# Deeper buffering in four stages of a two-layer kernel, and a fused compare-and-count

## The diff under test

Five edits. (1) The value buffer of layer 1's attention has four slots instead of two, filled and awaited in groups of two chunks. (2) Both attentions of layer 0 rotate three PSUM banks for scores instead of two. (3) The bisection makes 24 steps instead of 28, and the count is accumulated by the compare instruction, where a reduction did it. (4) The four causal mask tiles are no longer resident constants; they are loaded into SBUF at the start of the masked attention. (5) The input is staged through four buffers instead of two.

```diff
-    vbuf = ctx.sbuf("l1a_vbuf", [128, 2 * 1024], BF16, sc_b)
+    vbuf = ctx.sbuf("l1a_vbuf", [128, 4 * 1024], BF16, sc_b)
...
-                for ch in range(64):
-                    if ch >= 2:
-                        s_av.wait(e, ch - 1)
-                    s_vl[ch % 2].inc(e.dma_start(
-                        vbuf[:, (ch % 2) * 1024:(ch % 2 + 1) * 1024],
-                        vb_h.ap()[ch * 128:(ch + 1) * 128, :]), 16)
+                for grp in range(32):
+                    if grp >= 2:
+                        s_av.wait(e, 2 * (grp - 1))
+                    for c4 in range(2):
+                        ch = grp * 2 + c4
+                        s_vl[grp % 2].inc(e.dma_start(
+                            vbuf[:, ((grp % 2) * 2 + c4) * 1024:
+                                 ((grp % 2) * 2 + c4 + 1) * 1024],
+                            vb_h.ap()[ch * 128:(ch + 1) * 128, :]), 16)
...
-                    s_vl[ch % 2].wait(e, 16 * (ch // 2 + 1))
+                for grp in range(32):
+                    s_vl[grp % 2].wait(e, 16 * 2 * (grp // 2 + 1))
...
-            psc = [ctx.psum(f"l0a_psc{sq}{j}", [128, 512], F32, sc_a) for j in range(2)]
+            psc = [ctx.psum(f"l0a_psc{sq}{j}", [128, 512], F32, sc_a) for j in range(3)]
...
-                            if kk >= 2:
-                                s_ex.wait(e, kk - 1)
+                            if kk >= 3:
+                                s_ex.wait(e, kk - 2)
                             s_sc.inc(e.matmul(
-                                psc[kk % 2][:, :],
+                                psc[kk % 3][:, :],
...
-                for it in range(28):
+                for it in range(24):
...
                     vf.inc(e.tensor_scalar(cmp[:, :], rsc[:, :], bis[:, 2:3], None,
-                                           OP.is_gt), 1); v += 1
-                    vf.wait(e, v)
-                    vf.inc(e.reduce_sum(bis[:, 3:4], cmp[:, :], axis=AX.X), 1); v += 1
+                                           OP.is_gt, OP.add, accum_out=bis[:, 3:4]), 1); v += 1
...
-            psc = [ctx.psum(f"l0f_psc{sq}{j}", [128, 512], F32, sc_a) for j in range(2)]
+            psc = [ctx.psum(f"l0f_psc{sq}{j}", [128, 512], F32, sc_a) for j in range(3)]
...
+                for ci in range(4):
+                    s_cl.inc(e.dma_start(causb[:, ci * 512:(ci + 1) * 512],
+                                         ctx.cdram[f"caus{ci}"].ap()), 16)
...
-                                ctx.cb[f"caus{dd}"][:, :], OP.mult), 1)
+                                causb[:, dd * 512:(dd + 1) * 512], OP.mult), 1)
...
-    stage = ctx.sbuf("stage", [128, 2 * 1024], F32, sc_ph0)
+    stage = ctx.sbuf("stage", [128, 4 * 1024], F32, sc_ph0)
```

More of the change, by code:

```diff
@@ L842, in _ @@
                 prime(e, s_vl, s_av)
-                for ch in range(64):
-                    s_vl[ch % 2].wait(e, 16 * (ch // 2 + 1))
[L845 to L851, removed]
+                for grp in range(32):
+                    s_vl[grp % 2].wait(e, 16 * 2 * (grp // 2 + 1))
+                    for c4 in range(2):
+                        ch = grp * 2 + c4
+                        for oc in range(8):
+                            ins = e.matmul(
+                                po[oc][:, :],
+                                vbuf[:, ((grp % 2) * 2 + c4) * 1024 + oc * 128:
+                                     ((grp % 2) * 2 + c4) * 1024 + (oc + 1) * 128],
+                                gT[:, ch * 512:(ch + 1) * 512],
+                                start=(ch == 0), stop=(ch == 63))
+                        s_av.inc(ins, 1)
             @blk.scalar
@@ L1147, in _ @@
                     s_ex.inc(e.activation(ptb[:, nt * 512:(nt + 1) * 512],
-                                          psc[kk % 2][:, :], AF.Exp), 1)
+                                          psc[kk % 3][:, :], AF.Exp), 1)
             @blk.vector
@@ L1410, in _ @@
                     s_mm.inc(ins, 1)
-                vf.wait(e, 6 + 28 * 12 + 2)
+                vf.wait(e, 6 + 24 * 11 + 2)
                 for i in range(16):
@@ L1419, in _ @@
                 prime(e, s_go, vf)
-                vf.wait(e, 6 + 28 * 12 + 3)
+                vf.wait(e, 6 + 24 * 11 + 3)
                 s_go.inc(e.dma_start(gm_h.ap()[sq, 0], gmb[:, :]), 16)
@@ L1612, in emit_l0_ffn @@
         rstage = ctx.sbuf(f"l0f_rstage{sq}", [1, 2 * 512], BF16, sc_a)
+        causb = ctx.sbuf(f"l0f_causb{sq}", [128, 4 * 512], BF16, sc_a)
         qs = ctx.sbuf(f"l0f_qs{sq}", [64, 2 * 2048], BF16, sc_a)
@@ L1630, in sc_count @@
                 return 40 * hh
+            s_cl = ctx.sem()
             @blk.sync
             def _(e):
-                prime(e, s_hl, s_av)
+                prime(e, s_hl, s_av, s_cl)
+                for ci in range(4):
+                    s_cl.inc(e.dma_start(causb[:, ci * 512:(ci + 1) * 512],
+                                         ctx.cdram[f"caus{ci}"].ap()), 16)
                 for hh in range(16):
@@ L1694, in _ @@
                             s_ex.inc(e.activation(ptb[:, nt * 512:(nt + 1) * 512],
-                                                  psc[kk % 2][:, :], AF.Exp,
+                                                  psc[kk % 3][:, :], AF.Exp,
                                                   scale=0.125), 1)
@@ L1701, in _ @@
                 prime(e, s_av, s_ae, s_rst, s_rod, s_ex, s_mk)
+                s_cl.wait(e, 64)
                 kk = 0
@@ L1877, in build_program @@
     for k, v in cdefs.items():
-        if k in ("seln", "self"):
+        if k in ("seln", "self", "caus0", "caus1", "caus2", "caus3"):
             continue
@@ L1885, in build_program @@
     sc_ph0 = contextlib.ExitStack()
-    stage = ctx.sbuf("stage", [128, 2 * 1024], F32, sc_ph0)
-    s_xd = [ctx.sem("xd0"), ctx.sem("xd1")]
+    stage = ctx.sbuf("stage", [128, 4 * 1024], F32, sc_ph0)
+    s_xd = [ctx.sem(f"xd{j}") for j in range(4)]
     s_xc = ctx.sem("xc")
@@ L1895, in _ @@
             for i in range(N_TILE):
[L1896 to L1899, removed]
+                if i >= 4:
+                    s_xc.wait(e, i - 3)
+                s_xd[i % 4].inc(e.dma_start(
+                    stage[:, (i % 4) * 1024:(i % 4 + 1) * 1024],
                     x_in.ap()[i * 128:(i + 1) * 128, :]), 16)
@@ L1904, in _ @@
             for k in cdefs:
-                if k in ("seln", "self"):
+                if k in ("seln", "self", "caus0", "caus1", "caus2", "caus3"):
                     continue
                 s_cd.inc(e.dma_start(ctx.cb[k][:, :], cdram[k].ap()), 16)
-            s_cd.wait(e, 16 * (ncst - 2))
+            s_cd.wait(e, 16 * (ncst - 6))
         @blk.vector
@@ L1912, in _ @@
             for i in range(N_TILE):
-                s_xd[i % 2].wait(e, 16 * (i // 2 + 1))
+                s_xd[i % 4].wait(e, 16 * (i // 4 + 1))
                 s_xc.inc(e.tensor_copy(
                     tile(xres, i),
-                    stage[:, (i % 2) * 1024:(i % 2 + 1) * 1024]), 1)
+                    stage[:, (i % 4) * 1024:(i % 4 + 1) * 1024]), 1)
     sc_ph0.close()
```

## The computation

```python
# layer 0 attention: 16 heads of 64, covariance scores
cov = jnp.einsum('bhsd,bhtd->bhst', qc, kc) / D
scores = cov + q_var[..., :, None] * k_var[..., None, :] / D
out = jnp.einsum('bhst,bhtd->bhsd', softmax(scores), v)  # then @ Wo
...
# layer 0 feed-forward: dense causal attention (8 heads of 64) plus a branch
# that does the same among the k = t/8 = 256 best tokens of each head
scores = jnp.einsum('bth,hn->bnt', X, router_w)
_, idx = jax.lax.top_k(scores, k)
...
# layer 1 attention: a bank of 8192 keys and values
scores = jnp.einsum('btd,nd->btn', q, k)
gated = gelu(scores / norm * sqrt_n)
return jnp.einsum('btn,no->bto', gated, v)
...
# layer 1 feed-forward: a complex linear map with unfolded tensor-train weights
```

## The kernel as it stood

| what | value |
|---|---|
| time, median of 2 runs | 11090.85 us (11082.04 to 11099.67) |
| profiled execution: time / span of the slowest core | 10954.18 / 10952.6 us |
| spans of the eight cores | 10864.6 to 10952.6 us |
| granted TensorE clock, mean per core | 0.751 to 0.758 |
| busy: PE, ACT, DVE, POOL | 61%, 33%, 21%, 10% |
| memory read / written | 524.16 / 118.49 MB |

### Its profile

One profiled execution on the slowest core, in us unless ns is written; L12 is line 12 of the kernel. 1 busy time (PEld: TensorE's weight loads), 2 busy tenths in 40 slices (PEclk: granted clock), 3 DMA queues, 4 the chain that ended last, 5 costly groups with the idle time before them and its releaser, 6 DMA issues. The chain is left out here.

```text
span 10952.6 us, 93426 instructions; the slowest of 8 cores (10864.6 to 10952.6 us)
## 1 busy us (share of the span) xinstructions
PE 6728.9 (61%) x25256; PEld 2544.6 (23%) x25256; DVE 2272.4 (21%) x5382; ACT 3611.0 (33%) x5986; POOL 1067.4 (10%) x2035
## 2 busy tenths in 40 slices
PE   3557775456777417884178850028787768776834
PEld 1122222112222103221032210013333323332311
DVE  2010002101000365333653331100001110111042
ACT  2325553433555403553135531001112211221145
POOL 1210000120000005000050004430000000000000
PEclk9677776677777658776587775559998989888966
DMA  2110000111000002110021104444333323332321
GB/s 88 32 44 15 12 15 18 27 33 43 15 12 12 18 27 73 21 21 18 24 76 21 21 18 157 156 149 118 105 100 95 95 83 112 93 89 82 106 62 62
DMA packets 513098, 648.90 MB, mean 59 GB/s; under 512 B 210592, under 2 KB 341920, under 8 KB 512320
## 3 DMA queue, kind: packets, MB, share of 16 engines
q1 hardware_dynamic: 438816, 540.23, 17.5%
q0 software_dynamic: 73792, 102.69, 3.0%
HBM read 524.16 MB, written 118.49 MB: 59 GB/s over the span
## 5 line engine op out<-in xcount | busy, mean ns | idle before, releaser
L1147 ACT ACTIVATE l0a_ptb<-l0a_psc 128x512 bf16<-128x512 f32 x2048 | 1112.3, 595 | 844.9 <-PE l0a_psc L1123 789.1
L1123 PE MATMUL l0a_psc<-l0a_qkt 65*128 65x512 bf16 x2048 | 898.1, 470 | 431.7 <-ACT l0a_ptb L1147 353.7
L846 PE MATMUL l1a_po<-l1a_gT,l1a_vbuf 128*128 128x512 bf16 x4096 | 971.4, 385 | 306.3 <-DMA l1a_vbuf<-l1a_vb 302.9
L765 PE MATMUL l1a_psc<-l1a_qT,l1a_ktb 128*128 128x512 bf16 x4096 | 959.1, 400 | 93.1 <-DVE l1a_qT L795 89.8
L1694 ACT ACTIVATE l0f_ptb<-l0f_psc 128x512 bf16<-128x512 f32 x1280 | 708.8, 595 | 542.5 <-PE l0f_psc L1663 489.6
L1663 PE MATMUL l0f_psc<-l0f_qs,l0f_ks 64*128 64x512 bf16 x1280 | 554.7, 460 | 277.8 <-ACT l0f_ptb L1694 193.0
L1133 PE MATMUL l0a_pav<-l0a_ptb,l0a_vab 128*65 128x512 bf16 x2048 | 716.4, 526 | 0.0
L846 PEld LDWEIGHTS l1a_po<-l1a_gT,l1a_vbuf 128*128 128x128 bf16 x4096 | 374.3, 98 | 903.6 <-issue 549.1
L765 PEld LDWEIGHTS l1a_psc<-l1a_qT,l1a_ktb 128*128 128x128 bf16 x4096 | 415.8, 102 | 635.2 <-issue 300.0
L806 ACT ACTIVATE l1a_gT<-l1a_psc 128x512 bf16<-128x512 f32 x512 | 305.7, 597 | 622.8 <-PE l1a_psc L765 622.7
L342 DVE COPY oring_l1a_o<-opta_l1a_o 128x512 bf16<-128x512 bf16 x32 | 13.6, 424 | 2307.1 <-PE opta_l1a_o L328 2307.1
(11 more groups left out here) (288 smaller groups left out, 6962.1 us busy)
## 6 DMA issues: line engine op xcount, KB each, us to landing
l1a_ktb<-l1a_kT SPq DMA_DIRECT2D x1024, 128.0 KB, 2.3
l1a_vbuf<-l1a_vb SPq DMA_DIRECT2D x512, 256.0 KB, 2.6
l1a_stg<-l1a_k SPq DMA_DIRECT2D x64, 512.0 KB, 3.8
l1a_stg<-l1a_v SPq DMA_DIRECT2D x64, 512.0 KB
l1a_gstg<-l1a_kb SPq DMA_DIRECT2D x128, 256.0 KB, 2.7
stage<-x SPq DMA_DIRECT2D x32, 512.0 KB, 4.3
l1a_kb<-l1a_kbb POOLq DMA_DIRECT2D x64, 256.0 KB, 5.1
l1a_kT<-l1a_ktst POOLq DMA_DIRECT2D x512, 32.0 KB, 1.7
```

The costliest lines, as they stand in the source:

```text
L765: ins = e.matmul(buf[:, :], ktb[:, (sc % 2) * 4096 + dc * 512 + nt * 128: (sc % 2) * 4096 + dc * 512 + (nt + 1) * 128], qT[:, dc * 512:(dc ...
L846: ins = e.matmul(po[oc][:, :], vbuf[:, (ch % 2) * 1024 + oc * 128:(ch % 2) * 1024 + (oc + 1) * 128], gT[:, ch * 512:(ch + 1) * 512], start ...
L1123: s_sc.inc(e.matmul(psc[kk % 2][:, :], qkt[:, (2 + h % 2) * 2048 + nt * 128: (2 + h % 2) * 2048 + (nt + 1) * 128], qkt[:, (h % 2) * 2048 + ...
L1147: s_ex.inc(e.activation(ptb[:, nt * 512:(nt + 1) * 512], psc[kk % 2][:, :], AF.Exp), 1)
```

## Forecast, written ahead of the run

Five barrier-separated places, bound by ScalarE and TensorE waits and VectorE's search, add their gains: 235 + 115 + 280 + 140 + 25 - 5 = 790 us, so 11091 becomes about 10300 us, range 10100 to 10550.

## Measured

Change in run time: -8.5%.

| | before | after |
|---|---|---|
| time, median | 11076.06 us (10 runs, 10894.24 to 11142.71) | 10249.85 us (11 runs, 10002.51 to 10377.52) |
| profiled execution: time / span | 10954.18 / 10952.6 us | 10009.34 / 10007.8 us |
| spans of the eight cores | 10864.6 to 10952.6 us | 9978.3 to 10007.8 us |
| granted TensorE clock, mean per core | 0.751 to 0.758 | 0.763 to 0.765 |

The ratio is 0.9146, 95% interval [0.9015, 0.9278]: faster by 8.5%. The medians lie above the profiled times because in many executions one die (four of the eight cores), or both, ran at a lower clock, and the ratio leaves those out. Even the longest execution after the change (10377.52 us) is 4.7% shorter than the shortest before it (10894.24 us).

The account below looks back on a forecast made before the run.

Parts of the forecast that it names:

- Gaps between the exponentials of layer 0's attention: Layer 0's attention: ScalarE's short bubbles, 0.34 us per pair of exponentials, 160 us in all; a third bank removes them.
- Value matmuls one exponential earlier: Layer 0's attention: a third bank lets the last scores, hence value matmuls, begin one exponential earlier, 128 x 0.6 = 77 us.
- The low clock in the value matmuls: Way to end unimproved: TensorE at its low clock through the value matmuls of 256 groups, about 700 us more at most.
- Masked attention: Layer 0's feed-forward part, 490 us of waiting: bubbles about 55 us, earlier value matmuls 58 us, taken as 115 us.
- The reloaded masks: Masked attention in layer 0's feed-forward part: loading the masks again costs about 5 us.
- Value chunks: Bank attention: two chunks of compute, 3.8 us, cover a pair in flight; 280 us of TensorE's 306 us idle time go.
- Threshold search: VectorE's search: reduction disappears into the compare, four iterations go; 353 us become 188 or, with slower compare, 237; taken 140 us.
- Input: Input load: four buffers, paced by about 2.6 us per tile, give perhaps 25 us.

## Looking back

### Why the prediction was right

The main cause of the 904 us gained (core 0: 10882.7 to 9978.3 us) is the third score bank in the two attentions of layer 0, with 289 + 212 = 501 us; it works because TensorE may run three scores ahead and not two. With three banks kept and only the run-ahead put back to two, those two stages took 296 and 212 us more, and the waits of the kernel before came back. Second is the value buffer: with its two slots put back alone, the bank's attention took 265 us more. The threshold search brought 112 us and the input load 28 us; these two were read from their stages and instructions and not tried alone. The direction and the named places were right; not all of the terms within them were. Point by point:

- **Gaps between the exponentials of layer 0's attention: right mechanism, sized too small.** The forecast took 160 us of listed gaps away and left each exponential its 0.59 us. What it missed: it counted ScalarE as held up only where the profile lists a gap. A lone exponential takes 0.595 us, but two that are both ready start 0.50 us apart: the old trace shows a pair in 1.09 us, not 1.19 us, and its train of eight in 4.73 us (0.60 us each) was four such pairs with unlisted gaps of about 0.13 us. In the group read, 16 exponentials took 10.49 us (the train of eight, 0.41 us of gap, then four pairs every 1.42 us) and now take 7.95 us. Of the 2.54 us, 1.43 us are listed gaps, about 0.4 us unlisted ones, and the rest, about 0.7 us, is the overlap that the seven joints between pairs did not have. The Trainium skill, "ScalarE: Activation LUTs", section "What ACT_TABLE_LOAD costs", says that back-to-back ACTIVATEs overlap by about 93 ns; the trace agrees, with 595 - 497 = 98 ns.
- **Value matmuls one exponential earlier (77 us): not found against the kernel before.** The last score is now issued with three exponentials left instead of two, but three take 1.49 us in the denser train, and two took 1.42 us with their gap. So the value matmuls begin 0.95 us before the train's end, where they began 0.90 us before it, and ScalarE's wait between groups did not shrink: it was 5.55 and 4.37 us in turn and is 644.9 / 126 = 5.1 us. The denser train made up for this term in the total: 235 us forecast, 289 us measured. The start does matter once the train is dense: with a fourth bank it came 0.50 us earlier and the stage took 100 us less, and with the start held back by a wait for one more exponential it came 0.22 us later and the stage took 70 us more. In both runs the value matmuls changed too, from 736.7 us busy to 699.8 and 778.2 us, so the start alone is worth 64 and 28 us.
- **The low clock in the value matmuls, feared as the way to gain nothing: small.** In layer 0's attention the sixteen value matmuls of a group took 4.95 or 6.13 us in turn before and take 4.6 to 6.3 us in the stretch read after; in all they are busy for 736.7 us instead of 716.4 us, 20 us more. In the masked attention they are busy for 445.7 us instead of 476.4 us. The forecast's "about 700 us at most" does not follow from its own "16 x 0.2 us for each of 256 groups", which makes 819 us; with the masked groups' mean of ten score tiles it is 128 x 26 x 0.2 = 666 us.
- **Masked attention: too small by half.** Forecast 110 us with the reload, measured 212 us. It was scaled from the same listed gaps and missed the same overlap: its exponentials' busy time fell by 68 us (708.8 to 640.8 us) beside 145 us of idle time. Holding the value matmuls back cost 31 us here, where the forecast had put 58 us on their earlier start. The reloaded masks, put at 5 us, cost nothing that shows: they landed within 2.3 to 3.5 us, and no instruction waited for them.
- **Value chunks: right mechanism, and a size that came out by luck.** Forecast 280 us out of 306 us of waiting, measured 273 us. A chunk landed 2.6 us after its issue while the other slot held about 1.9 us of work; with two chunks per group TensorE ran up to 144 matmuls without a gap where it had stopped 0.9 us after every 16. But of the wait only 225 us went. TensorE still waits for the first chunks of a block (4.4 us in the one read) and about 1 us now and then later, 76 us in all, which the forecast left out. The other 49 us are busy time: matmuls in runs of 16 take 0.24 us each, unbroken ones 0.221 us. The forecast had no term for that.
- **Threshold search: the slower of the two cases named.** Forecast 140 us, between 165 us (compare at 1.27 us) and 116 us (compare at 2.27 us); the counting compare takes 2.33 + 0.07 us, and the gain is 112 us.
- **Input: right.** 25 us forecast, 28 us measured; transfers went from 194 to 273 GB/s in this stage. Up to 3 us of it may belong to the masks, whose four loads of 128 KB no longer fall into this stage. The preparation of the bank, which the change doesn't touch, took 10 us more on core 0; in the run with the value matmuls held back it took as long as before (994 us), so this is not shown to come from the change.

The sum came out as 790 us against 904 us on core 0. That 10300 us lies so near the median of 10249.85 us is partly luck: the forecast set out from 11091 us, while the profiled executions went from 10954.18 to 10009.34 us, a gain of 945 us, and 10009.34 us lies below the lower end of its range, 10100 us.

### What to carry to other kernels

Read an engine's real rate from start to start, not from the length of one instruction: a pair that takes 1.09 us where one takes 0.595 us says that the engine wants the next input before it ends, and a train of eight that takes 4.73 us instead of 4.07 us says that it doesn't get it. Then count how far the producer may run ahead. With two buffers an exponential's end, the signal, the matmul and the signal back all lie in one round, and a pair came every 1.22 us or, with TensorE's matmuls slower, every 1.42 us instead of every 0.99 us. The third buffer takes them out, and it is the loosened wait that brings it, not the memory: with three banks and a run-ahead of two, all that the third bank had brought was gone. The same gap at regular distances is the sign to look for; the Trainium skill, "Perfetto Trace Analysis", section "Optimization Strategy", takes such consistent bubbles as a hint that buffers run out, and here the trace agrees, with 0.34 us after every second exponential and 0.9 us after every second chunk.

### What the runs showed of the hardware

- In a train of exponentials (128 x 512, f32 from PSUM to bf16) the recorded durations are 592 to 739 ns, median 642 ns (592 to 598 ns before the change), while one starts every 0.497 us: the record of one instruction includes time in which it overlaps its neighbour.
- A compare on 8 x 2048 elements takes 1.27 us; with the accumulated sum it takes 2.33 us plus 0.07 us for the read, about what the separate reduction took (2.27 us). Fusing saved the plain compare, not the reduction.
- With chunks that come late, TensorE loses more than the wait: 16 matmuls (128 x 512) between two waits took 3.75 to 3.92 us, 0.24 us each, and 144 without a wait 0.221 us each.
- A stage whose code was the same in two runs (attention over the bank, core 0) took 2613 us at a granted clock of 0.89 with the changed kernel and 2695 us at 0.85 in the run with the value matmuls of layer 0 held back, where cores 2 to 5 took 2604 to 2609 us; in the run with two scores ahead core 7 ended 144 us after core 0. Edits worth 1% have to be read from their own stage.
